# Layer 1's epilogue units: where the squares of q and k are summed, and the order of the work around them

### Which function is being tuned?

```python
def _L0_attn_ref(x, wq, wk, wv, wo, q_scale, k_scale):
    def rms_norm(x, scale):
        x32 = x.astype(jnp.float32)
        mean2 = jnp.mean(jnp.square(x32), axis=-1, keepdims=True)
        return x32 * jax.lax.rsqrt(mean2 + EPS) * scale
    q = jnp.einsum('bse,ehd->bshd', x, wq)
    k = jnp.einsum('bse,ehd->bshd', x, wk)
    v = jnp.einsum('bse,ehd->bshd', x, wv)
    qn = rms_norm(q, q_scale)
    kn = rms_norm(k, k_scale)
    scores = jnp.einsum('bqhd,bkhd->bhqk', qn, kn)
    attn = jax.nn.softmax(scores, axis=-1)
    out = jnp.einsum('bhqk,bkhd->bqhd', attn, v)
    return jnp.einsum('bqhd,hde->bqe', out, wo)
...
x = L0_attn_x
x = x + _layernorm(_L0_attn_ref(_layernorm(x), ...))
x = x + _layernorm(_L0_ffn_ref(_layernorm(x), ...))
```

### What does the change do?

In the epilogue units the square of a tile, which was one ScalarE instruction of 128x512 and one reduction on VectorE, becomes four ScalarE instructions of 128x128, one for each head, whose accumulator writes the sum straight to `sumsq`. VectorE's four reductions are gone there. The orders of the four compute engines in these units are rewritten as well. Nothing else is touched: the other units of layer 1 keep `square` and `sum_squares`.

```diff
 # GpSimd, unit_1_epilogue
                 ln_power(ln + 0)
+                rms_power(V, 0)
+                split_high(U)
                 residual_x1(b)
-                rms_power(V, 0)
                 rms_power(V, 1)
-                split_high(U)
-                split_low(U)
                 ln_power(ln + 1)
                 rms_power(V, 2)
                 start_y(b)
                 ln_power(ln + 2)
                 rms_power(V, 3)
+                split_low(U)
                 xT_low(n, b)
 # ScalarE
+            def square_sums(V, i):
+
+                act.wait_ge(proj_done, 6 * V + i + 1)
+                act.wait_ge(sumsq_done, 4 * V + (i - 1 if i >= 2 else 0))
+                for h in range(GH):
+                    last = act.activation(scratch[:, i % 2, h * D:(h + 1) * D], ps_proj[i % 2][:, h * D:(h + 1) * D], ACT.Square,
+                                          accum_out=sumsq[:, i, h:h + 1])
+                last.then_inc(sumsq_done, 1)
+
 # ScalarE, unit_1_epilogue
                 copy_qkT(U, 0)
                 copy_qkT(U, 1)
-                square(V, 0)
+                square_sums(V, 0)
                 copy_qkT(U, 2)
                 copy_qkT(U, 3)
                 exp_head(U, 0, 0)
+                square_sums(V, 1)
                 exp_head(U, 1, 0)
-                square(V, 1)
+                copy_probsT(U, 0, 0)
                 exp_head(U, 2, 0)
-                copy_probsT(U, 0, 0)
-                square(V, 2)
                 copy_probsT(U, 1, 0)
                 exp_head(U, 3, 0)
                 o_high(U, 0, 0)
+                square_sums(V, 2)
                 copy_probsT(U, 2, 0)
+                square_sums(V, 3)
                 copy_probsT(U, 3, 0)
-                square(V, 3)
                 o_high(U, 1, 0)
+                xT_out(n, b, 0)
                 copy_v(U, 0, V)
-                xT_out(n, b, 0)
                 copy_v(U, 1, V)
 # VectorE, unit_1_epilogue
                 low_qkT(U, 0)
                 low_qkT(U, 1)
                 epilogue_1_out(b, 0)
-                sum_squares(V, 0)
+                row_max(U, 0, 0)
                 low_qkT(U, 2)
-                row_max(U, 0, 0)
-                row_max(U, 1, 0)
                 low_qkT(U, 3)
                 scale_qk(V, 0)
+                row_max(U, 1, 0)
                 normalise(U, 0, 0)
                 row_max(U, 2, 0)
-                sum_squares(V, 1)
                 normalise(U, 1, 0)
-                normalise(U, 2, 0)
+                scale_qk(V, 1)
                 row_max(U, 3, 0)
                 epilogue_1_stats(b, 1)
-                scale_qk(V, 1)
+                normalise(U, 2, 0)
                 epilogue_1_mean(b, 1)
                 normalise(U, 3, 0)
                 o_low(U, 0, 0)
-                sum_squares(V, 2)
                 epilogue_1_out(b, 1)
                 epilogue_1_stats(b, 2)
                 scale_qk(V, 2)
                 epilogue_1_mean(b, 2)
-                sum_squares(V, 3)
+                epilogue_1_out(b, 2)
                 o_low(U, 1, 0)
-                epilogue_1_out(b, 2)
                 scale_qk(V, 3)
                 add_y(U)
 # TensorE, unit_1_epilogue
                 project(V, 0, 0, w_v)
                 transpose_qk(U, 2)
                 scores(U, 0, 0, (xT_copied, xT_count))
-                scores(U, 1, 0)
                 transpose_qk(U, 3)
                 project(V, 1, 0, w_v)
+                scores(U, 1, 0)
                 scores(U, 2, 0)
                 project(V, 2, 0, w_v)
+                transpose_probs(U, 0, 0)
                 scores(U, 3, 0)
-                transpose_probs(U, 0, 0)
                 transpose_probs(U, 1, 0)
                 probs_v(U, 0, 0)
-                transpose_probs(U, 2, 0)
                 probs_v(U, 1, 0)
                 project(V, 3, 0, w_v)
+                transpose_probs(U, 2, 0)
                 transpose_probs(U, 3, 0)
+                out_project(U, 0, w_u)
                 probs_v(U, 2, 0)
-                out_project(U, 0, w_u)
+                out_project(U, 1, w_u)
                 probs_v(U, 3, 0)
-                out_project(U, 1, w_u)
                 project(V, 4, 0, w_v)
+                transpose_x(n, U)
                 out_project(U, 2, w_u)
-                transpose_x(n, U)
                 out_project(U, 3, w_u)
                 project(V, 5, 0, w_v)
```

### What does the profiler show before the change?

One profiled execution on the slowest core, in us unless ns is written; L12 is line 12 of the kernel. 1 busy time (PEld: TensorE's weight loads), 2 busy tenths in 40 slices (PEclk: granted clock), 3 DMA queues, 4 the chain that ended last, 5 costly groups with the idle time before them and its releaser, 6 DMA issues.

```text
span 1426.1 us, 32227 instructions
## 1 busy us (share of the span) xinstructions
PE 1383.6 (97%) x9061; PEld 1242.6 (87%) x9061; DVE 1144.5 (80%) x3133; ACT 896.8 (63%) x2461; POOL 407.5 (29%) x507
## 2 busy tenths in 40 slices
PE   5999999999999999999999999999999999999997
PEld 4888888888888888788889999999999998998886
DVE  6877766766766766989899888888888888888778
ACT  4656655655655656666566666666666665667974
POOL 3434333333333333555531111111111111111455
PEclk9999999999999999999999999999999999999999
DMA  4121111111111111222244444444444444442002
GB/s 148 55 78 60 66 68 52 64 68 51 64 69 51 63 69 59 82 74 81 87 122 132 132 132 133 132 132 132 133 132 132 131 132 124 124 121 67 12 30 67
DMA packets 77557, 130.54 MB, mean 92 GB/s; under 512 B 10928, under 2 KB 17360, under 8 KB 77520
## 3 DMA queue, kind: packets, MB, share of 16 engines
q1 hardware_dynamic: 77376, 130.00, 29.8%
q10 hardware_dynamic: 144, 0.07, 0.0%
HBM read 26.22 MB, written 4.19 MB: 21 GB/s over the span
## 4 chain that ended last, share of the span: by engine, by line
PE 87%; ACT 4%; DVE 3%; issue 3%; DMA 1%; POOL 1%; SPq 0%; ACTq 0%; DVEq 0%; POOLq 0%
PE ps_proj L1752 23%; PE ps_proj L1719 12%; PE ps_y L1841 12%; PE ps_o L1828 8%; PE ps_s L1801 7%; PE ps_tr L1815 7%; PE ps_o L1830 6%; PE ps_s L1797 6%; PE ps_tr L1769 4%; PE ps_proj L1883 1%; DMA y<-in_weights 1%; PE ps_s L1855 1%; ACT xT_full L669 1%; ACT scratch L681 0%; ACT probs L634 0%
## 5 line engine op out<-in xcount | busy, mean ns | idle before, releaser
L1073 DVE TENSOR_SCALAR probs<-probs,inv_sum 128x256 f32<-128x256 f32 (+1 forms) x512 | 168.1, 371 | 9.1
L634 ACT ACTIVATE probs<-probs,neg_max 128x128 f32<-128x128 f32 (+1 forms) x256 | 114.1, 452 | 93.2 <-DVE neg_max L1062 93.2
L1841 PE MATMUL ps_y<-w_high,oT_high 128*128 128x256 f32 (+1 forms) x512 | 155.7, 304 | 2.3 <-DVE oT_low L1085 1.8
L1828 PE MATMUL ps_o<-probsT,v 128*128 128x256 f32 x512 | 153.7, 382 | 3.9 <-ACT probsT L614 2.7
L1719 PE MATMUL ps_proj<-xq_high,w_high 128*128 128x256 f32 x512 | 156.9, 306 | 0.0
L398 POOL CAST w_high<-w_stage (+1 forms) x64 | 39.1, 611 | 403.4 <-DMA w_stage<-in_weights 403.4
L1719 PE MATMUL ps_proj<-xq_low,w_high 128*128 128x256 f32 x512 | 144.8, 283 | 0.0
L1719 PE MATMUL ps_proj<-xq_high,w_low 128*128 128x256 f32 x512 | 144.6, 282 | 0.0
L1841 PE MATMUL ps_y<-w_low,oT_high 128*128 128x256 f32 (+1 forms) x512 | 143.7, 281 | 0.0
L1841 PE MATMUL ps_y<-w_high,oT_low 128*128 128x256 f32 (+1 forms) x512 | 143.6, 280 | 0.0
L428 POOL TENSOR_TENSOR meansq<-sumsq,eps_sum 128x4 f32<-128x4 f32 x128 | 28.0, 219 | 390.6 <-DVE sumsq L1015 390.6
(11 more groups left out here) (219 smaller groups left out, 4299.5 us busy)
## 6 DMA issues: line engine op xcount, KB each, us to landing
w_stage<-in_weights SPq DMA_DIRECT2D x64, 256.0 KB, 2.6
scratch<-rot_a SPq DMA_DIRECT2D x128, 128.0 KB, 2.3
base_sum<-rot_b SPq DMA_DIRECT2D x128, 128.0 KB, 2.3
xq_high<-xT_high SPq DMA_DIRECT2D x63, 256.0 KB, 2.3
xq_low<-xT_low SPq DMA_DIRECT2D x63, 256.0 KB, 2.4
xv_high<-xT_high SPq DMA_DIRECT2D x63, 256.0 KB, 2.3
xv_low<-xT_low SPq DMA_DIRECT2D x63, 256.0 KB, 2.4
res<-in_x SPq DMA_DIRECT2D x14, 256.0 KB, 2.7
```

Source lines behind the costliest of these rows:

```text
L634: last = act.activation(probs[:, h, t, 0:n], src, ACT.Exp, scale=1.0 if layer == 0 else -1.0, bias=neg_max[:, h, t:t + 1], accum_out=row_s ...
L1073: last = dve.tensor_scalar(probs[:, h, t, 0:n], probs[:, h, t, 0:n], inv_sum[:, h, t:t + 1], None, ALU.mult)
L1828: pe.matmul(ps_o[:, base:base + T], v[:, 0, h * D:(h + 1) * D], probsT[:, h % 2, 0], start=True, stop=(layer == 1))
L1841: last = pe.matmul(ps_y[:, t * E:(t + 1) * E], oT_part[a][:, h, t * P:(t + 1) * P], w_cols(base, 6 + h // 2, (h % 2) * E, E, w), start=(h ...
```

### How fast was the old version?

| what | value |
|---|---|
| median of 3 runs | 1426.9 us (1426.31 to 1427.41) |
| profiled execution: its own time | 1427.93 us |
| profiled execution: its span | 1426.1 us |
| PE busy over the span | 1383.6 us (97%) |
| DVE busy | 1144.5 us (80%) |
| ACT busy | 896.8 us (63%) |
| POOL busy | 407.5 us (29%) |
| chain that ended last, by engine | PE 87%, ACT 4%, DVE 3%, issue 3% |
| granted PE clock | 0.994 of full |
| one DVE `sumsq<-scratch` (L1015), median | 0.678 us |
| one epilogue unit, from 615.42 us on | 23.17 us |

### Faster or slower?

The edit hardly moved the run time (-0.44%).

The change makes the kernel faster: 1420.56 us (median of 6 runs, 1419.76 to 1422.48) against 1426.97 us for the kernel before (6 runs, 1426.31 to 1427.84). The ratio is 0.9956, 95% interval 0.9945 to 0.9967, so 6.4 us less. The profiled execution took 1419.76 us, its span is 1418.0 us.

What follows compares the result with a forecast made beforehand. PE was taken as the bound in the six epilogue units. From 1426.9 us, 5.0 us for vanished gaps came off and 0.6 us for new waits came on, giving 1422.5 us, range 1420.6 to 1425.6.

Steps and rivals of the forecast that it cites:

- PE as the bound, two gaps to vanish, one to stay: Epilogue units: PE busy 22.16 of 23.17 us; gaps of 0.39 and 0.44 us vanish, the 0.18 us one stays.
- That is 0.83 us in each of six units: Gain in the six epilogue units from the 0.39 and 0.44 us gaps vanishing, 5.0 us in all.
- About 0.1 us a unit: Small new waits before the scores or the products with v in the epilogue units, 0.6 us in all.
- The cost on ScalarE: Four accumulated squares take at most 1.8 us against about 0.5; ACT rises from 14.45 to at most 19.7 us a unit.
- The path to a slower kernel: One longer square, 1.3 us on ACT, lands on PE in every epilogue unit: about 1434.7 us; chance of slower 0.07.
- VectorE's relief as a side effect: VectorE's busy time in an epilogue unit falls from 20.65 by 2.7 us; PE's new order was to remove the gaps.
- At most 1.01 us a unit can be won: PE's idle time in one epilogue unit of 23.17 us, busy for 22.16 us, taken as the most to win.

### Why was the prediction right in its mechanism and short in its size?

**Main cause.** In the six epilogue units TensorE stood waiting for about 1.2 us of each unit of 23.17 us, ahead of the third head's scores and ahead of the first product with v. The new order on TensorE puts other work there, and moving the sums of squares to ScalarE takes 2.8 us off VectorE, of which this order needs at most 1.9 us; the unit falls to 22.16 us, the six units from 138.56 to 132.74 us, 5.82 us of the 6.4 us that the medians differ by (ratio 0.9956, 0.9945 to 0.9967). Neither half does it alone: with only the squares moved a unit took 23.24 us and the kernel 1427.82 us (ratio 1.0009), since both gaps lie between TensorE's own steps and ScalarE's answer to them, with only the orders changed 23.26 us and 1427.18 us (ratio 1.0004), with both 22.16 us and 1420.56 us. The best that the new orders gave with the full reductions on VectorE, two of them moved in its queue, was 23.03 us and 1425.4 us (ratio 0.9988).

**PE as the bound, two gaps to vanish, one to stay: right.** The prediction took TensorE for the bound and expected the gaps of 0.39 us (ahead of the third head's scores) and 0.44 us (ahead of the first product with v) to vanish. They are in none of the six units after; the 0.18 us for the low part of q and k stands, as forecast. (Between the first transposed probabilities and the product that needs them stand the fourth head's scores and one head's transposes, not the scores and two as the prediction has it; the room was enough all the same.) With one swap taken back, so that the first head's probabilities are again transposed behind the fourth head's scores, the 0.44 us came back where it had been and the kernel took 1424.79 us. That one swap is worth 136.90 - 132.74 = 4.16 us of the six units, 0.69 us a unit.

**"That is 0.83 us in each of six units": the term that was mis-sized.** The sum took idle time at face value. Timeline of PE before, ahead of the two gaps:

```profile
623.98 0.40 PE L1752 MATMUL ps_proj<-w_high,xq_low 128*128 128x512 f32 x1
...
627.64 1.04 PE L1815 MATMUL ps_tr<-ident_sb,probs 128*128 128x128 f32 x8
```

and of PE after, two heads' transposes with no wait behind them:

```profile
628.01 1.04 PE L1820 MATMUL ps_tr<-ident_sb,probs 128*128 128x128 f32 x8
628.80 0.36 PE L1846 MATMUL ps_y<-w_high,oT_high 128*128 128x256 f32 x1
```

From start to start, the first gap lay between matmuls at 623.98 and 624.76 us, 0.78 us, where the same step without a wait takes 620.15 - 619.92 = 0.23 us in the kernel after: 0.55 us lost for 0.39 us shown. The second lost 0.69 us for 0.44 us shown: the product began 629.12 - 627.64 = 1.48 us behind the start of the two heads' transposes, which take 628.80 - 628.01 = 0.79 us when nothing waits. Together 1.24 us a unit, not 0.83. The difference is overlap: in a full stream the row of a projection's matmul lasts 0.39 us and the next starts 0.23 us behind it, the transposes' row lasts 1.04 us and the next starts after 0.79 us. These 0.16 and 0.25 us are lost at the wait, while they count as busy.

**"About 0.1 us a unit" of new waits: too small, too.** The second product with v now waits for the copy of the second head's probabilities, 0.47 us idle on the weight loads, nothing shown on the matmuls. Its start comes 625.65 - 624.55 = 1.10 us behind the first product's, against 0.87 us in the kernel with only the orders changed:

```profile
628.39 0.60 PE L1837 MATMUL ps_o<-probsT,v 128*128 128x256 f32 x2
...
629.26 0.68 PE L1837 MATMUL ps_o<-probsT,v 128*128 128x256 f32 x2
```

So the new wait costs at least 0.23 us. Gain and loss were both underrated and partly cancel; the net, 0.97 us a unit, came out above the forecast of 0.73 us (0.83 less 0.1). In six units that is 1.4 us of the 1.9 us by which 1420.56 us lies below the predicted 1422.5 us; it is 0.04 us under the low end of the range, 1420.6 us. The other 0.5 us lies outside the six units, 0.34 us of it in a shorter wait of TensorE in the unit behind them.

**The cost on ScalarE: bounded, and the bound was loose.** The prediction allowed 1.8 us for the four accumulated squares of a tile, from exponentials of twice the width; measured is 1.02 us against 0.50 us for the plain square, 2.1 us a unit more. Under the new orders all of it is off the path: with the plain squares on ScalarE, and the reductions on VectorE cut to 0.21 us each, ScalarE was busy for 14.36 us of a unit of 22.18 us, with the accumulated squares for 16.54 us of 22.16 us. The path to a slower kernel, 1.3 us more a unit from one longer square landing on TensorE, did not come about.

**VectorE's relief as a side effect: the step that the prediction missed.** The prediction counted VectorE's 2.7 us only as load that falls, and took the new order on TensorE to remove the gaps by itself. That order does remove them, but with the reductions left on VectorE (20.04 us busy in a unit) four new waits take their place, all ended by VectorE: ahead of the second head's transposes (0.37 us idle on the weight loads), the fifth projection (0.31 us), the transposes of x (0.78 us) and the third head's part of the output projection (0.18 us). Putting two of the reductions elsewhere gave a unit of 23.03 us. Cutting each reduction from 0.68 to 0.21 us, by summing only 16 of the 128 squares of a head, with every step and wait in place, gave 22.18 us, the length of the changed kernel. So it is VectorE's time in front of what TensorE needs, not the number of steps from square to scale. Whether some third placement could reach 22.2 us with the full reductions is open; two were tried. With the accumulated squares and all new orders but TensorE's the kernel took 1435.45 us, so the orders belong together; which of the other three engines' orders is needed was not tested.

**"At most 1.01 us a unit can be won": wrong as a bound.** Matmuls were busy for 22.16 of 23.17 us, 1.01 us of room; one unit shrank by just that, to 22.16 us, and 0.26 us of room still shows, with the same matmuls. That the shrinkage equals the bound is chance: the busy time itself fell, to 21.90 us. The weight loads stood at 19.15 of 23.17 us (83%) before and at 19.05 of 22.16 us (86%) after, the same work in less time. The Trainium skill, Perfetto Trace Analysis, section Identifying the Most-Contended Engine, holds that matmul busy time is a poor measure of TensorE's headroom because matmuls are pipelined, and names the share of weight-load time as one of two better ones; the traces agree by these numbers. The same page, section Optimizing Scalar/DVE Operations, says that moving work to ScalarE can pay where VectorE is saturated. Here VectorE was at 20.65 of 23.17 us (89%), and the move paid nothing under the old orders and about 1.1 us a unit under the new ones.

### What carries over to other kernels?

Where one engine is the bound and all orders are written by hand, try a new order together with the relief of the engine that feeds it: here the relief alone was worth nothing, the new orders alone nothing or, with the reductions better placed, 0.15 us a unit, the two together 0.97 us. Size a wait of TensorE from start to start against the same step without one, and read the weight loads' rows for waits that the matmuls' rows hide. Before leaving out work to test an engine's share, keep its steps and waits and shorten only its duration; that tells time from chain.

### What did the runs show of the hardware?

An accumulated activation is two instructions in the profile, the function and a read of the accumulator. On 128x128 from PSUM they show 0.28 and about 0.2 us but follow each other every 0.25 us; the 128x256 exponentials every 0.45 us, a plain 128x512 square in 0.50 us. The Trainium skill, ScalarE: Activation LUTs, section What ACT_TABLE_LOAD costs, gives 186 ns + 0.833 ns a column for an activation with immediate operands, an estimate of 293 ns for 128 columns and 613 ns for 512; the rows show a mean of 285 ns and 600 ns. From the overlap of 93 ns that the same section gives for activations back to back, one would get an estimate of 200 ns from start to start; the measured 250 ns is with the accumulator's read in between.

The start of the program varies by itself: the first addition to `y` came between 50.98 and 52.88 us in the kernels here that are alike up to there, a spread of 1.9 us, a third of the effect under study. The additions to `y` on either side of the changed units take that out.
